# Masked attention's loads and measurements by tile, the first gate products one stage earlier, and the experts' first step in another order

### What is the reference?

```python
x = x + softmax(where(mask, -inf, (ctx Wq + bq) @ (ctx Wk + bk).T * 128 ** -0.5 * layernorm(x)))
# quantized feed-forward, on layernorm(x): columns reordered, rows scaled to 448, rounded to fp8
g = qlinear(qx, w_gate)[:, idx]; u = qlinear(qx, w_up)[:, idx]
x = x + qlinear(quantize((silu(g) * u)[:, idx]), w_down)
x = x + latent_attention(layernorm(x), ctx)
# experts, on layernorm(x): top 2 of 32 by h @ Wr.T, gates renormalized
aw = sigmoid(attr @ Wa)
x = x + einsum(gates, h @ U, V) * (0.9 + 0.2 * (gates @ aw))
```

### Which lines change?

Masked attention: x of batch 0 is loaded and measured tile by tile, the first tiles and the masks ahead of the weights; context, keys, masks and shifts are made per batch or tile inside the loop; VectorE measures six tiles before the first tile's work, and then one with each tile. The token's mean is derived from the mean of the old x, so the update no longer sums its output. The index list comes laid out by partition, and the gathers have a semaphore for each group of scales.

Quantizing to gated: the gate products of tile 0 are put between the last four items of the quantizing stage, into a PSUM tile that outlasts it. The gated stage no longer waits at its end for its last four stores; the latent stage waits for them behind its first loads and ahead of its first copies. Four small ScalarE activations are made early, ahead of the first use of their function.

Experts: the experts' weights by attribute are loaded and made in the latent stage's tail; in the first step the scores come ahead of the hidden products and are turned in the middle of them, and statistics of the third pair move behind the gates.

```diff
+        first_loaded = [sem(f"a_first_loaded{t}") for t in range(TPB)]
+        x_loaded = [sem(f"a_x_loaded{b}") for b in range(1, B)]
+        ctx_loaded = [sem(f"a_ctx_loaded{b}") for b in range(B)]
...
+            for t in range(2):
+                load_first(t)
+            sp.dma_start(mask8[:], d["attn_mask"].rearrange("(t p) l -> p t l", p=P)).then_inc(m_loaded, 16)
+            sp.dma_start(pad8[:], d["pad_mask"].rearrange("(o b) l -> o b l", o=1).broadcast_to([P, B, S])).then_inc(m_loaded, 16)
+            for t in range(2, TPB):
+                load_first(t)
             sp.dma_start(wT[:, 0, :], d["L0_WqT"]).then_inc(w_loaded, 16)
             sp.dma_start(wT[:, 1, :], d["L0_WkT"]).then_inc(w_loaded, 16)
+            load_ctx(0)
             sp.dma_start(bias_qk[:, 0:1], d["L0_xattn_bq"].rearrange("(p o) -> p o", o=1)).then_inc(w_loaded, 16)
             sp.dma_start(bias_qk[:, 1:2], d["L0_xattn_bk"].rearrange("(p o) -> p o", o=1)).then_inc(w_loaded, 16)
-            sp.dma_start(ctxT[:], d["ctxT"]).then_inc(w_loaded, 16)
-            x_rows = d["x"].rearrange("(n p) c -> p n c", p=P)
-            for b in range(B):
-                sp.dma_start(x_res[:, TPB * b:TPB * (b + 1), :], x_rows[:, TPB * b:TPB * (b + 1), :]).then_inc(x_loaded[b], 16)
-                if b == 0:
-                    sp.dma_start(mask8[:], d["attn_mask"].rearrange("(t p) l -> p t l", p=P)).then_inc(m_loaded, 16)
-                    sp.dma_start(pad8[:], d["pad_mask"].rearrange("(o b) l -> o b l", o=1).broadcast_to([P, B, S])).then_inc(m_loaded, 16)
-            sp.dma_start(w_in["idx"][:], d["down_idx"].rearrange("(c p) -> p c", p=P), allow_slow_non_contiguous=True).then_inc(w_in["idx_loaded"], 16)
+            load_x(1)
+            sp.dma_start(w_in["idx"][:], d["down_idx"]).then_inc(w_in["idx_loaded"], 16)
+            load_ctx(1)
+            for b in range(2, B):
+                load_x(b)
+                load_ctx(b)
...
+            def shifts_of(b):
+
                 tiles = slice(TPB * b, TPB * (b + 1))
                 pool.wait_ge(stats_done, (2 * TPB + 2) * (b + 1))
                 pool.tensor_tensor(rstd[:, tiles], var_eps[:, tiles], m_half[:, tiles], ALU.pow).then_inc(rstd_done, 1)
                 pool.wait_ge(rstd_done, b + 1)
                 pool.tensor_tensor(shift[:, tiles], neg_mean[:, tiles], rstd[:, tiles], ALU.mult).then_inc(shifts, 1)
-
-            def token_means(b):
-
-                tiles = slice(TPB * b, TPB * (b + 1))
-                pool.wait_ge(x_done, TPB * (b + 1))
-                pool.tensor_scalar(tok["neg_mean"][:, tiles], tok["sum"][:, tiles], -1.0 / D, 0.0, ALU.mult, ALU.add).then_inc(tok_means, 1)
-
-            gathers = [(h * FC + c, w, c) for h, w in enumerate(("L0_ffn_w_gate", "L0_ffn_w_up")) for c in range(FC)]
+                pool.tensor_scalar(tok["neg_mean"][:, tiles], neg_mean[:, tiles], 1.0, -1.0 / D, ALU.mult, ALU.add).then_inc(tok_means, 1)
+
+            def gather(row):
+
+                w, c = ("L0_ffn_w_gate", "L0_ffn_w_up")[row // FC], row % FC
+                group = next(g for g, (first, last) in enumerate(TOPS) if first <= row < last)
+                pool.indirect_dma_start(w_in["raw"][:, row, :], None, d[w],
+                                        bass.IndirectOffsetOnAxis(ap=w_in["idx"][:, c:c + 1], axis=0)).then_inc(w_in["gathered"][group], 16)
+
+            shifts_of(0)
             pool.wait_ge(w_in["idx_loaded"], 16)
-            for n in range(TPB, NT):
-
-                for _ in range(2):
-                    if gathers:
-                        row, w, c = gathers.pop(0)
-                        pool.indirect_dma_start(w_in["raw"][:, row, :], None, d[w],
-                                                bass.IndirectOffsetOnAxis(ap=w_in["idx"][:, c:c + 1], axis=0)).then_inc(w_in["gathered"], 16)
-                if n % TPB == 2:
-                    token_means(n // TPB - 1)
-            token_means(B - 1)
+            for row in range(2 * FC):
+                if row == 6:
+                    shifts_of(1)
+                if row == 17:
+                    shifts_of(2)
+                gather(row)
+            shifts_of(3)
...
+            def keys(b):
+                pe.wait_ge(ctx_loaded[b], 16)
+                after(pe, k_ready, b - 1)
+                pe.matmul(ps_k[:, b % 2, :], wT[:, 1, :], ctxT[:, b * S:(b + 1) * S], start=True, stop=True).then_inc(k_mm, 1)
...
+            def make_mask(t):
+                act.activation(mask_bias[:, t, :], mask8[:, t, :], ACT.Copy, scale=MASKED).then_inc(mask_made, 1)
+
+            def make_pad(b):
+                act.activation(pad_bias[:, b, :], pad8[:, b, :], ACT.Copy, scale=MASKED).then_inc(pad_made, 1)
+
+            act.wait_ge(halves, 1)
+            act.activation(warm[:], m_half[:], ACT.Exp)
             act.wait_ge(m_loaded, 32)
-            act.activation(mask_bias[:], mask8[:], ACT.Copy, scale=MASKED).then_inc(bias_made, 1)
-            act.activation(pad_bias[:], pad8[:], ACT.Copy, scale=MASKED).then_inc(bias_made, 1)
+            make_mask(0)
+            make_pad(0)
             act.wait_ge(id_zero, 2)
-            act.activation(ident_h[:], ident[:], ACT.Copy).then_inc(bias_made, 1)
+            act.activation(ident_h[:], ident[:], ACT.Copy).then_inc(ident_made, 1)
+            make_mask(1)
+            act.wait_ge(w_loaded, 64)
+            keep_queries(0)
+            keep_keys(0)
...
+                if n < 2:
+                    make_mask(n + 2)
+                if n % TPB == 1 and n + 3 < NT:
+                    make_pad(n // TPB + 1)
                 if n % TPB == TPB - 2 and n + 2 < NT:
+                    keep_keys(n // TPB + 1)
                     keep_queries(n // TPB + 1)
                 if n >= SQUARE_LAG:
...
+            def statistics(n):
+
+                if n < TPB:
+                    dve.wait_ge(first_loaded[n], 16)
+                elif n % TPB == 0:
+                    dve.wait_ge(x_loaded[n // TPB - 1], 16)
+                dve.bn_stats(stats[:, n, :], x_res[:, n, :]).then_inc(stats_done, 1)
+
...
-                dve.scalar_tensor_tensor(x_res[:, n, :], prob[:, s, :], rinv[:, s:s + 1], x_res[:, n, :],
-                                         ALU.mult, ALU.add, accum_out=tok["sum"][:, n:n + 1]).then_inc(x_done, 1)
+                dve.scalar_tensor_tensor(x_res[:, n, :], prob[:, s, :], rinv[:, s:s + 1], x_res[:, n, :], ALU.mult, ALU.add).then_inc(x_done, 1)
...
-            for b in range(B):
-                statistics(b)
+            for n in range(TPB):
+                statistics(n)
+            moments(0)
+            for n in range(TPB, STATS_AHEAD):
+                statistics(n)
             for n in range(NT):
+                if n + STATS_AHEAD < NT:
+                    statistics(n + STATS_AHEAD)
+                    if (n + STATS_AHEAD) % TPB == TPB - 1:
+                        moments((n + STATS_AHEAD) // TPB)
                 tile(n, n % TPB, n // TPB)
             update(NT - 1, 1)
             dve.wait_ge(x_done, NT)
 
 
+STATS_AHEAD = TPB + 2
...
+            def first_gate(j):
+
+                if j == 0:
+                    pe.wait_ge(kept, DOWN)
+                    pe.wait_ge(mid_done, H)
+                else:
+                    pe.wait_ge(b_lo, H - 2 + j)
+                a, b = ((0, 512), (512, 1024), (1024, FF))[j]
+                for c in range(KC):
+                    pe.matmul(ps_first[:, j, :b - a], qT[:, 0, c, :], w_guT[:, c, a:b], start=(c == 0), stop=(c == KC - 1))
+
             pe.wait_ge(ids, 4)
             for o in range(ALL):
                 heads(o)
+                if o >= ALL - 4 and o < ALL - 1:
+                    first_gate(o - (ALL - 4))
...
+                dve.wait_ge(gathered[g], 16 * (last - first))
...
-            dve.wait_ge(gathered, 16 * N)
...
+            sp.wait_ge(x_stored, 16 * (B - 1))
             for n in range(NT - TPB, NT):
                 sp.wait_ge(x_done, n + 1)
                 sp.dma_start(x_rows[:, n, :], x_res[:, n, :]).then_inc(x_stored, 16)
-            sp.wait_ge(x_stored, 16 * (B - 1 + TPB))
...
+            act.activation(warm[:], out_scale[:], ACT.Silu)
...
-            hidden(0, 0, ps_g, gate_out, gate_mm)
+            pe.sem_inc(gate_mm, 1)
             hidden(0, FF, ps_u, up_out, up_mm)
...
+            act.activation(warm[:], ident[:, :1], ACT.Exp)
             act.wait_ge(l_in["kr_loaded"], 16)
             act.activation(kr_w[:, :, 0, :], kr_raw[:, :2, :], ACT.Copy).then_inc(kr_hi, 1)
             act.activation(kr_parts[:, :, 0, :], kr_raw[:], ACT.Copy).then_inc(kr_hi, 1)
+            act.wait_ge(l_in["x_stored"], 16 * (B - 1 + TPB))
             for t in range(TPB):
...
+            def load_gates():
+
+                sp.wait_ge(e_in["u_lo"], KC)
+                sp.dma_start(l_in["attr"], d["attr"].rearrange("(o e) a -> o e a", o=1).broadcast_to([P, E, 32])).then_inc(e_in["aw_loaded"], 16)
```

(105 more changed lines are left out.)

38 lines of the change are left out of this document (11 added, 27 removed).

### What did one profiled run look like?

The page is one execution under the profiler, slowest core; times in us unless marked ns, Lnnn a source line. Parts: engine busy times, 40 slices in busy tenths (PEclk is TensorE's granted clock), DMA queues, the critical chain, the costliest instruction groups (busy, mean ns, idle before and its releaser), DMA issues. The chain is left out here.

```text
span 1233.3 us, 18075 instructions
## 1 busy us (share of the span) xinstructions
PE 1088.5 (88%) x5477; PEld 819.2 (66%) x5493; DVE 954.9 (77%) x1771; ACT 714.7 (58%) x1451; POOL 445.7 (36%) x410
## 2 busy tenths in 40 slices
PE   4646777988647999999999999999999999998998
PEld 1235553444325678888888888888888888876886
DVE  5979977999846777777778778778777777767874
ACT  4977895776734666565565656656556555632221
POOL 2642003666564434333343334334333334410000
PEclk9966778999877999999999999999999999998999
DMA  8645794010118462673753665654665483302001
GB/s 294 179 148 194 255 310 122 1 69 35 43 43 251 141 203 64 189 243 90 240 163 98 196 202 141 209 170 134 198 176 153 142 257 103 104 17 87 35 35 51
DMA packets 81892, 178.35 MB, mean 145 GB/s; under 512 B 9997, under 2 KB 33063, under 8 KB 81447
## 3 DMA queue, kind: packets, MB, share of 16 engines
q1 hardware_dynamic: 80071, 171.84, 44.9%
q0 software_dynamic: 1760, 5.77, 1.7%
HBM read 108.35 MB, written 34.62 MB: 116 GB/s over the span
## 5 line engine op out<-in xcount | busy, mean ns | idle before, releaser
L1385 POOL TENSOR_TENSOR l_prob_or_e_rows<-l_prob_or_e_rows,l_rinv 128x512 f32<-128x512 f32 x256 | 269.3, 1052 | 431.8 <-DVE l_rinv L1671 431.8
L1578 ACT ACTIVATE l_pT_or_e_work<-l_psp 128x512 fp32r<-128x512 f32 x256 | 153.3, 599 | 210.4 <-PE l_psp L1455 210.2
L1468 PE MATMUL l_psc<-l_pT_or_e_work,l_kv 128*128 128x512 f32 x768 | 243.4, 425 | 4.2 <-DVE l_pT_or_e_work L1682 4.2
L1678 DVE TENSOR_REDUCE l_nmax<-l_pss 128x1 f32<-128x512 f32 x256 | 175.8, 687 | 54.7 <-PE l_pss L1448 53.4
L1583 ACT ACTIVATE l_prob_or_e_rows<-l_pss,l_nmax 128x512 f32<-128x512 f32 x256 | 175.6, 686 | 70.9 <-DVE l_nmax L1678 70.1
L1682 DVE TENSOR_TENSOR l_pT_or_e_work<-l_psp,l_pT_or_e_work 128x512 fp32r<-128x512 f32 x256 | 176.4, 689 | 48.1 <-ACT l_pT_or_e_work L1578 45.3
L1485 PE MATMUL l_pso<-l_outw,l_cT 128*128 128x512 f32 x744 | 203.1, 395 | 1.0 <-DVE l_acc L1690 1.0
L1448 PE MATMUL l_pss<-l_kst_or_e_vw,l_qst 128*128 128x512 f32 x512 | 163.8, 401 | 3.1 <-ACT l_prob_or_e_rows L1583 3.1
L1485 PEld LDWEIGHTS l_pso<-l_outw,l_cT 128*128 128x128 f32 x744 | 137.9, 188 | 37.8 <-issue 3.1
L1455 PE MATMUL l_psp<-ident,l_prob_or_e_rows 128*128 128x128 f32 x1024 | 155.1, 274 | 0.7 <-POOL l_prob_or_e_rows L1385 0.6
L1455 PEld LDWEIGHTS l_psp<-ident,l_prob_or_e_rows 128*128 128x128 f32 x1024 | 128.2, 141 | 38.4 <-POOL l_prob_or_e_rows L1385 4.0
(11 more groups left out here) (238 smaller groups left out, 1781.8 us busy)
## 6 DMA issues: line engine op xcount, KB each, us to landing
l_kst_or_e_vw<-l_kpair SPq DMA_DIRECT2D x128, 256.0 KB, 4.4
l_outw<-s_b SPq DMA_DIRECT2D x64, 512.0 KB, 6.6
l_aw<-s_a SPq DMA_DIRECT2D x32, 512.0 KB, 3.3
s_b<-w_bparts SPq DMA_DIRECT2D x16, 512.0 KB, 4.3
s_xT<-l_xTnext SPq DMA_DIRECT2D x12, 512.0 KB, 5.1
l_xT_or_e_uw<-s_xT SPq DMA_DIRECT2D x12, 512.0 KB, 5.1
w_outweights<-in_head_weights SPq DMA_DIRECT2D x16, 320.0 KB, 4.7
w_midweights<-in_head_weights SPq DMA_DIRECT2D x16, 288.0 KB, 4.8
```

Source lines behind the costliest of these rows:

```text
L1385: pool.tensor_tensor(prob[:, j % 4, :], prob[:, j % 4, :], rinv[:, j % 4:j % 4 + 1].broadcast_to([P, S]), ALU.mult).then_inc(normed, 1)
L1468: ins = pe.matmul(ps_c[:, slot, :], kv[:, x, c, :], pT[:, slot, y, c, :], start=(c == 0 and m == 0), stop=(c == TPB - 1 and m == 2))
L1578: act.activation(pT[:, (at // 4) % 2, 0, :, (at % 4) * P:(at % 4 + 1) * P], ps_p[:, at % 2, :].rearrange("p (c n) -> p c n", n=P), ACT.Cop ...
L1678: dve.tensor_reduce(nmax[:, j % 4:j % 4 + 1], ps_s[:, j % 2, :], AX_X, ALU.max, negate=True).then_inc(max_done, 1)
```

### How fast was the old version?

| | us |
|---|---|
| time, median of 3 runs (lowest to highest) | 1233.0 (1232.72 to 1233.8) |
| profiled execution, its own time | 1235.09 |
| its span | 1233.3 |
| TensorE busy (share of span) | 1088.5 (88%) |
| VectorE busy | 954.9 (77%) |
| ScalarE busy | 714.7 (58%) |
| GpSimd busy | 445.7 (36%) |
| granted TensorE clock, mean | 0.941 |

### What happened to the run time?

The kernel now needs 1.0% less time.

| | us |
|---|---|
| time before, median of 4 runs (lowest to highest) | 1233.4 (1232.72 to 1235.12) |
| time after, median of 4 runs | 1220.8 (1218.77 to 1222.78) |
| ratio, with its 95% interval | 0.9896 (0.9876 to 0.9915) |
| profiled execution after, its own time and its span | 1222.78, 1221.0 |

The account below looks back on a forecast made before the run. Masked attention was taken as held by VectorE, ScalarE nearly as full, with savings at stage borders reaching the program's end. Terms of 3, 2.5, 2 and 4.5 us summed to 12 us, giving 1221 us, range 1214 to 1229.

Parts of the forecast that it names:

- The experts: 4.5 us forecast: Experts' first step: scores ahead of the hidden products save 4.5 us, since hidden product 1 must still come.
- the choosing begins some 6 us earlier: Experts, first pair: with the scores first, not turned behind both hidden products at 1113.93, choosing starts some 6 us earlier.
- Masked attention: 3 us forecast: Masked attention: first tile's work at 15.2 instead of 25.74, stage ending near 59; 3 us counted as ScalarE gets more work.
- the forecast 13.3: Masked attention: batch 1's data, at 16.55 behind about 3.6 MB, estimated at 13.3 with about 2.9 MB ahead.
- Dropping the sum: Masked attention: dropping the sum saves about one us.
- Start of the gated stage: 2.5 us forecast: Gated stage's start: VectorE's 6.47 us wait shrinks as gate products fit TensorE's gaps late in quantizing; 2.5 us saved.
- The up products became the ones awaited: Gated stage's start: with gate products made earlier, the up products are then awaited, leaving a gain of 2.5 us.
- End of the gated stage: 2 us forecast: Gated stage's end: of 2.6 us between the last addition's end and 356.00, the awaited stores should be 2.
- The way to a slower kernel: Latent stage: reordering shifts TensorE's granted clock, losing 2%, 15 us, ending at 1236; chance of slower 0.04.

### Why was the prediction right, and where it was not?

The time was forecast at 1221 us and measured at 1220.8, but the parts of that sum were not all right: one was too large, one had the wrong cause, and two ended a little off. That the total is within 0.2 us is in part luck: masked attention gave 1.3 us less than forecast and the experts 1.1 us more, and 1.2 us of the profile's gain lie in the quantizing stage, for which nothing was forecast. All these are lengths in one execution of each kernel.

**Main cause.** The largest part of the gain, 5.6 of 12.3 us, is the experts' first step, and it needed both halves of the change there: TensorE's scores ahead of the hidden products, and VectorE's early work (weights by attribute, statistics) moved away from before the first choice. Before, the turned scores came late, and VectorE was late as well: it waited for the attribute load, made the weights, and measured a pair of tiles ahead of its first choice. In the kernel before, whose experts start at 1106.51 (the wait for the attributes, the choice, and TensorE's next work):

```profile
1112.06 1.23 DVE L2010 TENSOR_TENSOR e_attr<-e_attr,e_wa 128x1024 f32<-128x1024 f32 x1 [4.45 <-DMA e_wa<-in_Wa]
...
1116.71 0.29 DVE L2030 TENSOR_REDUCE e_sc<-e_psr 128x64 f32<-128x128 f32 x1
...
1118.76 1.09 PE L1915 MATMUL e_psx<-ident,l_prob_or_e_rows 128*128 128x128 f32 x4 [4.49 <-DVE l_pT_or_e_work L2000]
```

The choice began 10.2 us after the stage's start there, and 4.3 us after it in the changed kernel. With TensorE's old order alone put back it began at 9.4 us, with VectorE's old work alone put back at 10.1: either one left in place held the choice. With TensorE's old order put back the stage took 125.65 us, with VectorE's old work put back 126.39, with neither 121.15 (121.0 to 121.2 in four further kernels), and with both, in the kernel before, 126.79.

**The experts: 4.5 us forecast, 5.6 measured.** The forecast said that with the scores first the choosing begins some 6 us earlier. With both halves it began 5.9 us earlier. The step failed as put: it credits the order, and with the order alone (VectorE's old work put back) the choice came 10.1 us after the stage's start although the scores were turned at 2.7. Its size held for the chain that it followed, the first turn of weighed hidden products, which came 4.2 us earlier. The other 1.4 us go with TensorE's clock, which no run set apart: before, TensorE stood still for 4 us waiting for the choice and was then granted 0.50 and 0.75 of its clock in the next two stretches of 4 us, in the changed kernel 1.00 at the same step, after a spell of 0.68 in the stage's first 4 us. The Trainium skill, page TensorE: Matmul & The Clock Gate, section "HAM oscillation — how this bites in real kernels", tells that a wait between groups of matmuls can bring the array back to its slower clock, so that the next group starts slow. The trace agrees, with those 0.50 behind 4.49 us without a matmul.

**Masked attention: 3 us forecast, 1.7 measured, and by another way.** The forecast moved the first tile to 15.2 us and counted the gain from there. The first tile did start 8.4 us earlier, at 17.34, but the last update ended 0.2 us later. VectorE's work in this stage is the same wherever the measuring stands (46.6 us busy before, 46.8 after), so only its idle time could give anything, and that stayed at 15.8 us (62.38 less 46.57; 62.58 less 46.82). The step that failed is to count a gain at the first tile as a gain at the last: the data of batch 1 came at 15.02 instead of the forecast 13.3, and VectorE then waited 2.7 us in the loop, for ScalarE's normalized x and for TensorE's scores, against 1.0 us before; other executions of the same code put 1.3 to 3.0 us of such waits down to TensorE's scores. ScalarE and TensorE had got the making of masks and keys between the tiles; whether that is the reason was not tried. Dropping the sum, counted as about one, took 0.3 us from VectorE's busy time. With the old loads and the old measuring put back, and the rest of the change kept, the stage was 2.1 us shorter in its one profile (61.01 instead of 63.09; 62.06 to 63.62 in four other kernels with the new loads), and the kernel took 1220.49 us, as fast as with them. What did gain is the mean taken from the old x: it rid the stage's end of a last small GpSimd operation. With that operation alone put back, the border, the time from a stage's last work to GpSimd's first operation of the next, went from 0.5 to 2.4 us and the time from 1220.8 to 1223.85 us.

**Start of the gated stage: 2.5 us forecast, 2.3 measured.** With the first gate products made in the quantizing stage, that stage took 122.4 to 124.7 us, against 123.55 and 123.60 in the two kernels without them there, so no cost shows there. The up products became the ones awaited, as forecast: VectorE idles 2.51 us for them. The last gate step is 2.8 us earlier in the stage than before (127.69 after 130.48 us); with the products alone put back it is 2.5 us later again, and the kernel took 1222.76 us. The stage's length is a weaker sign: it was 162.4 to 164.0 us in the kernels with the products moved, and 163.7 with them put back.

**End of the gated stage: 2 us forecast, 1.7 measured.** With the wait for the stores alone put back, the border was 2.45 us instead of 0.77, and the time 1225.23 us, 2.7 us more than the border explains. The latent stage's own wait for the same stores cost nothing that its length shows (749.14 us where the stores had landed before, 749.0 to 749.2 in four kernels where only the latent stage waits for them). The Trainium skill, page DMA: Bandwidth & Descriptors, section "Anatomy of one DMA — SWDGE (gpsimd) path", puts the fixed cost of a transfer at about 2.0 us, most of it the receipt of the write, and tells this of transfers that GpSimd issues. The store here is SyncE's, and with the wait in place 2.4 us passed from its issue (349.06) to the next stage (351.48).

**The way to a slower kernel did not come.** The risk named was that the latent stage loses 2% to TensorE's clock; it took 750.91 us after 750.64, and was granted 0.98 of the clock in both.

**Not accounted for.** The quantizing stage was 1.2 us shorter in the changed kernel's profile. The six experiments, five of them with the same quantizing code as the changed kernel, took 122.6 to 124.7 us there, and the kernel before 123.6, so this lies within the spread between executions, and no effect of the change is shown. It stands in the total of this one profile all the same. The changed kernel's latent stage (750.91 us) has such a spread too: it took 749.0 to 749.2 us in five experiments with the same code there.

### What carries over to other kernels?

Where one engine holds a stage, do not count from when its first tile starts but from how long it idles until the stage's end: work that only changes place gives nothing. Where a step needs two engines' results, look at when each would be ready alone; here either half of the reordering gave 0.4 or 1.1 us, both gave 5.6. And read the stage borders: a store awaited there, or one small late operation on an engine that was otherwise finished, cost 1.7 to 1.9 us each.

### What did the runs show of the hardware?

- One GpSimd operation of 0.19 us at the end of masked attention put 2.13 us between itself and the next stage (62.65 to 64.78, and 61.69 to 63.83 where it was put back), while the border without it took 0.5 us. At the end of the gated stage GpSimd is also the last to work, and there the border took 0.77 us. The stages differ in that GpSimd issued 22 indirect loads in the first; whether that is the reason was not tried.
- Moving the weights by attribute to the latent stage's tail has a price at the border. VectorE's last addition of the latent stage starts 0.68 us after TensorE's last matmul there instead of 0.04. TensorE idled 2.1 us until the experts instead of 1.3 to 1.4, and was granted 0.66 to 0.71 of its clock in the experts' first 4 us in all six profiles with the move, against 1.00 in the two without it. The turned scores came at 3.7 us of the stage in the changed kernel, and at 2.7 where the weights were made in the experts.
